# A shared expert woven into attention: whole rounds in the odd steps, and no piece ahead of the odd projections

**Trace summary.** The page is one execution under the profiler, slowest core; times in us unless marked ns, Lnnn a source line. Parts: engine busy times, 40 slices in busy tenths (PEclk is TensorE's granted clock), DMA queues, the critical chain, the costliest instruction groups (busy, mean ns, idle before and its releaser), DMA issues.

```text
span 605.2 us, 10905 instructions
## 1 busy us (share of the span) xinstructions
PE 554.8 (92%) x3360; PEld 420.1 (69%) x3361; DVE 282.4 (47%) x871; ACT 220.7 (36%) x656; POOL 149.9 (25%) x189
## 2 busy tenths in 40 slices
PE   5598999999999999998885899999999999999993
PEld 3487778777887777776673566776666667766663
DVE  1234435666556675666667133433333344333331
ACT  1144444433444444433320233333333333333331
POOL 0000000041226222250575022222222222222222
PEclk9789878999999999999867899999999999999997
DMA  6600232331233301000923333334333433443321
GB/s 230 171 10 23 64 98 97 97 92 59 71 115 111 121 19 30 13 23 25 251 60 83 89 74 83 78 85 96 85 79 78 84 79 78 92 90 84 78 42 17
DMA packets 41191, 49.28 MB, mean 81 GB/s; under 512 B 5458, under 2 KB 32776, under 8 KB 41032
## 3 DMA queue, kind: packets, MB, share of 16 engines
q1 hardware_dynamic: 32302, 41.80, 23.7%
q0 software_dynamic: 7744, 6.40, 7.5%
q10 hardware_dynamic: 1114, 0.68, 0.4%
HBM read 35.78 MB, written 12.98 MB: 81 GB/s over the span
## 4 chain that ended last, share of the span: by engine, by line
PE 75%; DVE 13%; issue 3%; POOL 2%; DMA 2%; ACT 2%; SPq 1%; POOLq 0%; DVEq 0%; ACTq 0%
PE ps L661 15%; PE ps L684 12%; PE ps L669 9%; PE ps L495 6%; PE ps L545 5%; PE ps L532 5%; PE ps L675 4%; PE ps L536 4%; PE ps L449 3%; PE ps L485 3%; PE ps L394 2%; DVE rows L1063 1%; DVE ubuf L1082 1%; PE ps L510 1%; DMA cst<-in_consts 1%
## 5 line engine op out<-in xcount | busy, mean ns | idle before, releaser
L661 PE MATMUL ps<-w,xT 128*128 x288 | 104.8, 487 | 0.9 <-ACT xT L876 0.9
L969 POOL DMA_INDIRECT acc<-yout,idx x36 | 56.5, 1568 | 195.6 <-DVE meta L1378 97.5
L1366 DVE TENSOR_SCALAR ubuf<-ps 128x384 f32<-128x384 f32 x72 | 39.9, 554 | 132.1 <-PE ps L669 132.1
L684 PEld LDWEIGHTS ps<-wdn,hTs 128*128 128x128 f32 x432 | 69.2, 190 | 20.0 <-issue 20.0
L684 PE MATMUL ps<-wdn,hTs 128*128 x432 | 79.8, 335 | 0.7 <-ACT hTs L870 0.7
L870 ACT COPY hTs<-ps 128x384 f32<-128x384 f32 x72 | 34.4, 479 | 110.3 <-PE ps L675 110.3
L661 PEld LDWEIGHTS ps<-w,xT 128*128 128x128 f32 x288 | 49.2, 190 | 20.5 <-issue 1.1
L903 POOL TENSOR_TENSOR st<-st,cst 114x1 f32<-114x1 f32 x32 | 6.3, 198 | 209.6 <-DVE st L1058 140.0
L669 PE MATMUL ps<-wtail,xT 64*128 64x384 f32 x288 | 56.2, 508 | 0.0
L785 ACT ACTIVATE prob<-ps,smx 114x114 f32<-114x114 f32 x192 | 50.4, 400 | 1.2 <-DVE smx L1036 1.2
L532 PE MATMUL ps<-x2p,wsh 128*128 128x228 f32 x192 | 47.7, 372 | 0.0
(11 more groups left out here) (163 smaller groups left out, 854.5 us busy)
## 6 DMA issues: line engine op xcount, KB each, us to landing
wtail<-in_w SPq DMA_DIRECT2D x72, 192.0 KB, 3.1
w<-in_w SPq DMA_DIRECT2D x16, 384.0 KB, 4.0
wdn<-in_w SPq DMA_DIRECT2D x8, 576.0 KB, 6.5
xs<-filler SPq DMA_DIRECT2D x8, 485.0 KB, 6.7
xin<-xs SPq DMA_DIRECT2D x36, 97.0 KB
w<-in_patches SPq DMA_DIRECT2D x1, 1332.0 KB, 10.9
acc<-hsum SPq DMA_DIRECT2D x12, 85.5 KB
h<-in_txt SPq DMA_DIRECT2D x15, 57.8 KB
```

Of the source, the lines that this page charges most:

```text
L661: mm(ps[:, 2 * up + half, 0:HALF], xT[s][:, 0, :], w13[:, e, at:at + HALF], start=True, stop=False)
L684: last = mm(ps[:, 6, 0:D], hT[half][:, k, :], wdn[:, e, kk * D:(kk + 1) * D], start=(kk == 0), stop=(kk == I // P - 1))
L969: pool.indirect_dma_start(acc[:, :], bass.IndirectOffsetOnAxis(idx[s][:, 0:1], 0), yout[s][:, :], None, compute_op=ALU.add).then_inc(y_out ...
L1366: V.tensor_scalar(ubuf[half][:, 0:HALF], ps[:, 2 + half, 0:HALF], -LIMIT, LIMIT, ALU.max, ALU.min)\
```

**Starting point.**

- time, median of 3 runs: 613.21 us (610.35 to 615.91)
- profiled execution: its own time: 607.07 us
- profiled execution: span: 605.2 us
- mean granted TensorE clock: 0.953
- busy: PE, PEld: 554.8 us (92%), 420.1 us (69%)
- busy: DVE, ACT, POOL: 282.4 us (47%), 220.7 us (36%), 149.9 us (25%)
- PE busy from 220 to 280 us (attention): 57.90 of 60.00 us
- PE busy from 320 to 600 us (routed experts): 266.77 of 280.00 us

**Task.**

```python
def _expert(xf, W1, W2, W3):                      # W1, W3: 192 x 768, W2: 768 x 192
    gate = jnp.minimum(xf @ W1, LIMIT)
    up = jnp.clip(xf @ W3, -LIMIT, LIMIT)
    return jax.nn.silu(gate) * up @ W2

h = concat([patch_embedding(x), txt], axis=1)     # 16 x 114 x 192
h = h + attention(layernorm(h))                   # 12 heads of 16, gated LoRA of 8 experts on q, k, v
x2 = layernorm(h)
scores = sqrt(softplus(x2 @ gate_w)); top 2 of (scores + gate_bias), weights normalised
h = h + _expert(x2, w1s, w2s, w3s) + sum over the top 2 of weight * _expert(x2, w1[e], w2[e], w3[e])
```

**Modification.** Rounds 1 and 2 of a pair, and all three rounds of the last pair, are now issued in one piece each: full-height products of the first half, the 64-row products of both halves, full-height products of the second half. Round 1 moves wholly to its place behind `transpose_x2` of the odd step, round 2 wholly to its place behind `transpose_hg` of the odd step. The second image's down projection is cut into blocks 0 and 1, ahead of the projection of the even step, and blocks 2 to 5 at its old place in the odd step. Nothing stands between `transpose_o` and `project` in an odd step, nor in the first even step that has a pair. Round 0 keeps its two pieces. Only TensorE's program is changed.

```diff
--- before.py
+++ after.py
@@ -520,32 +520,51 @@
                 last.then_inc(rank_ps, 1)
 
 
-            def shared_in(p, r, c):
+            def shared_in(p, r, c=None):
                 k = ROUNDS * p + r
-                if c == 0 and k >= 1:
+                if c != 1 and k >= 1:
                     before = k if k <= ROUNDS * (PAIRS - 1) else k - 1
                     pe.wait_ge(act_done, before)
                     pe.wait_ge(gs_done, min(before, ROUNDS * (PAIRS - 1)))
                     pe.wait_ge(clip_done, before)
-                at, to = (2 * r + c) * P, slice(c * N2, (c + 1) * N2)
-                for up in range(2):
-                    mm(bank(up_banks(k)[up])[:, to], wsh[:, up * I + at:up * I + at + P], x2p[p % 2][:, 0, :],
-                       start=True, stop=False)
-                for up, done in ((0, g_ps), (1, u_ps)):
-                    part = slice(up * PP, (up + 1) * PP)
-                    last = mm(bank(up_banks(k)[up])[:, to], wst[part, at:at + P], x2p[p % 2][part, 1, :], start=False, stop=True)
-                    if c == 1:
-                        last.then_inc(done, 1)
-
-            def shared_down(p, m):
-                pe.wait_ge(hh_done, ROUNDS * (p + 1))
-                if m == 0 and p >= 1:
-                    pe.wait_ge(sum_done, 2 * p)
-                for kk in range(I // P):
+
+                def whole(c, first):
+                    at, to = (2 * r + c) * P, slice(c * N2, (c + 1) * N2)
+                    for up, done in ((0, g_ps), (1, u_ps)):
+                        last = mm(bank(up_banks(k)[up])[:, to], wsh[:, up * I + at:up * I + at + P], x2p[p % 2][:, 0, :],
+                                  start=first, stop=not first)
+                        if c == 1 and not first:
+                            last.then_inc(done, 1)
+
+                def halves(c, first):
+                    at, to = (2 * r + c) * P, slice(c * N2, (c + 1) * N2)
+                    for up, done in ((0, g_ps), (1, u_ps)):
+                        part = slice(up * PP, (up + 1) * PP)
+                        last = mm(bank(up_banks(k)[up])[:, to], wst[part, at:at + P], x2p[p % 2][part, 1, :],
+                                  start=first, stop=not first)
+                        if c == 1 and not first:
+                            last.then_inc(done, 1)
+
+                if c in (0, None):
+                    whole(0, True)
+                    halves(0, False)
+                if c is None:
+                    halves(1, True)
+                    whole(1, False)
+                elif c == 1:
+                    whole(1, True)
+                    halves(1, False)
+
+            def shared_down(p, m, blocks=range(I // P)):
+                if blocks[0] == 0:
+                    pe.wait_ge(hh_done, ROUNDS * (p + 1))
+                    if m == 0 and p >= 1:
+                        pe.wait_ge(sum_done, 2 * p)
+                for kk in blocks:
                     last = mm(bank(out_bank(p))[0:N, m * D:(m + 1) * D],
                               hidden_of(p, kk // 2)[:, kk % 2, m * N:(m + 1) * N], wdns[:, kk * D:(kk + 1) * D],
                               start=(kk == 0), stop=(kk == I // P - 1))
-                if m == 1:
+                if m == 1 and kk == I // P - 1:
                     last.then_inc(y_ps, 1)
 
             def step(n):
@@ -561,7 +580,7 @@
                 if n >= 1:
                     transpose_x2(n - 1)
                 if shared and odd:
-                    shared_in(p, 1, 1)
+                    shared_in(p, 1)
                 elif shared and p >= 1:
                     shared_down(p - 1, 0)
                 elif not shared:
@@ -572,7 +591,7 @@
                     logits(n - 1)
                 transpose_p(n, 0)
                 if shared and odd and p >= 1:
-                    shared_down(p - 1, 1)
+                    shared_down(p - 1, 1, range(2, I // P))
                 elif shared and not odd:
                     shared_in(p, 0, 0)
                 elif not shared:
@@ -582,7 +601,7 @@
                 if n + 1 < B:
                     transpose_hg(n + 1)
                 if shared and odd:
-                    shared_in(p, 2, 0)
+                    shared_in(p, 2)
                 elif shared:
                     shared_in(p, 0, 1)
                 else:
@@ -595,10 +614,8 @@
                 if n - 3 in LAST_OF:
                     pe.wait_ge(rank_copied, LAST_OF[n - 3] + 1)
                 transpose_o(n)
-                if shared and odd:
-                    shared_in(p, 2, 1)
-                elif shared:
-                    shared_in(p, 1, 0)
+                if shared and not odd and p >= 1:
+                    shared_down(p - 1, 1, range(2))
                 project(n)
 
             embed0()
@@ -636,15 +653,12 @@
             logits(B - 1)
             for m in range(2):
                 shared_down(z - 1, m)
-            shared_in(z, 0, 0)
-            shared_in(z, 0, 1)
+            shared_in(z, 0)
             pe.wait_ge(pT_done, 2 * B)
-            shared_in(z, 1, 0)
-            shared_in(z, 1, 1)
+            shared_in(z, 1)
             pe.wait_ge(rank_copied, last)
             rank(last)
-            shared_in(z, 2, 0)
-            shared_in(z, 2, 1)
+            shared_in(z, 2)
             for m in range(2):
                 shared_down(z, m)
 
```

**Effect.** New time over old: 1.0153, so slower.

The changed kernel took 621.88 us (median of 20 runs) beside 610.23 us for the kernel before (20 runs): ratio 1.0153, 95% interval 1.0122 to 1.0184. It is slower, and outside the range.

What follows compares the result with a forecast made beforehand. TensorE was taken to set the pace through attention and the shared expert, so only its instruction order counted. The sum -4.7 + 3.2 + 1.5 = 0 gave about 613.0 us, between 608.0 and 617.5.

Steps and rivals of the forecast that it cites:

- -4.7 + 3.2 + 1.5 = 0: Us saved by merged rounds, added by odd projections waiting for oT, and added by round 1 ending later.
- the price of round 1's late end: Steps with routing work: round 1 ends 1.2 us later, TensorE loses some 0.6 us in four steps, 1.5 counted.
- the two early steps: Steps with nothing ahead of the projection before the change; they waited 0.9 us together, 0.45 each, for oT.
- seven times, 3.2 us counted: Six odd steps and the first even one: projection waits for ScalarE's copy of oT, 0.45 us each.
- the 0.2 to 0.33 us given: Saving per merged round from one 64-row part instead of two; seventeen rounds give 3.5 to 5.5 us, 4.7 taken.
- The slower rival: Round 1's late clip and activation delay exponentials and xh about 1 us every odd step; near 619.5 us; over-1%-slower chance 0.09.

**Why the prediction was wrong.**

**The main cause.** The change leaves TensorE idle for 1.4 to 1.6 us, six times, waiting for VectorE, and behind most of these waits its granted clock falls from 2.4 to 1.2 GHz for 3.4 to 17 us. The waits are for xh (the input of a small transpose, three times) and for hsum (the residual sum, three times). With nothing changed but five redundant products put into each of these waits, 1.2% of the kernel's time came back (ratio to the kernel before 1.003 instead of 1.0153, about 7.5 of 9.3 us). Over eight attention steps TensorE took 136.4 us before, 150.8 us in the profiled execution after the change, and 140.0 us with the waits filled, at full clock throughout: 3.6 us are the waits' own length less what the merges save, 10.8 us are the clock. That execution was longer than most. With the waits for xh and hsum taken away by another order of VectorE's instructions, TensorE's program untouched, the ratio was 0.9965 (0.9913 to 1.0018). Span times (1 - clock) went from 602.8 x 0.040 = 24 us in the fastest run before to 614.3 x 0.058 = 36 us in the fastest after. This rises by as much as the span, though it is an upper bound, since idle time within a half-rate stretch costs nothing extra.

The Trainium skill, "TensorE: Matmul & The Clock Gate", section "What's actually happening", says that a gate passes half or all of the clock pulses by how busy the array has been of late. The traces agree in the main: between 100 and 280 us the clock was 1.00 before, 0.95, 0.85 and 0.97 by thirds after, and 1.00 again with the long waits filled; but not every long wait was followed by a fall.

**The step that failed: the clock was left out of the sum.** The prediction added up terms as if every microsecond of TensorE's work kept its length, -4.7 + 3.2 + 1.5 = 0. It had read that TensorE was busy almost without a gap, and put what longer gaps do to its rate at nothing, without a reason. Measured, the filled waits gave back about 7.5 of the 9.3 us lost.

**The second step that failed: the price of round 1's late end.** Round 1 of the shared expert, issued in one piece, ends later, and VectorE waits for it before it clips the result. It was seen that VectorE stands in order behind the round and that xh comes late in steps with routing work; it was priced at 0.6 us in each of four steps, of which 1.5 us were counted, with no reason given for less than 2.4. Measured: the wait grew from 0.45 to 1.39 us in three steps, 2.9 us in all. VectorE's chain from the clip to xh is 5.36 us in both kernels, so the whole delay of 1.3 us (the wait ahead of the clip went from 0.36 to 1.68 us) passes on, while TensorE came only about 0.4 us later. That VectorE's order is what makes xh late is shown: with the softplus run ahead of the clip, during the wait for the round, the waits for xh vanished.

**A cost not seen at all: the even projection.** The piece of 1.47 us ahead of the projection of an even step became 0.65 us of down products. In the three steps where VectorE places rows ahead of the residual, TensorE had been waiting 0.7 us for hsum; now it waits 1.54 to 1.60 us, 2.6 us more in all. The prediction looked for the price of shorter work only at the odd projection. The wait for rt behind the last step, not in the sum either, grew from 1.25 to 2.50 us. An estimate from all these rows is -3.7 + 3.4 + 2.9 + 2.6 + 1.25, some 6 us, where the prediction's sum was 0, before the clock is counted.

**What held.** A projection with nothing ahead of it waits 0.43 us for oT, as forecast from the two early steps. It does so eight times, 3.4 us (forecast seven times, 3.2 us counted). Alone, with round 2 merged, it left the time as it was: ratio 1.0018 (0.9979 to 1.0057).

**Held in kind, sized too high.** A merged round saves 0.22 us, near the low end of the 0.2 to 0.33 us given; for the fourteen in the steps that is 3.1 us, and 3.7 us if the three behind them save as much, which was not measured, where 4.7 was counted. The Trainium skill, "TensorEngine Tiling (Array Packing)", section "Key Properties", says that a change of tiling mode drains TensorE. The trace agrees in direction: the merged round, with one stretch of 64-row products instead of two, took 2.72 us instead of 2.94 us.

**The slower rival was the better forecast.** It named the late clip and xh and gave 619.5 us, that is 1% over 613.2; but it blamed exponentials and every odd step. The long waits stand only in steps with routing work, and in the profiled execution the rate of the work behind them cost more than the waits. As the clock was not in its sum either, its nearness to the measured ratio is in part luck.

**What stays open.** Not every long wait is followed by a fall: in the profile of the changed kernel four of six were, and with the softplus ahead of the clip and the residual ahead of the placing of rows on VectorE three waits of 1.76 to 2.13 us for rows were followed by none. One profile each does not tell why. The split between waits and clock over the whole kernel is open as well: the rows give some 6 us of the 9.3 to the waits less the merges, while the filling gives 7.5 back. The filled kernel was granted a somewhat higher clock than the kernel before (0.964 beside 0.960 in the fastest runs), so its ratio of 1.003 makes the waits look cheaper than they are. How much belongs to the late xh and how much to hsum is open too: with only the softplus moved the ratio was 1.0048 (1.0004 to 1.0092), with only the residual moved 1.0102 (1.0011 to 1.0193). The kernel before has falls of its own: between 60 and 95 us its clock fell twice, behind waits of 0.31, 0.83 and 0.46 us in a row and behind one of 1.12 us, some 14 us at the half rate in all. The first of these falls comes at 61 to 63 us in every profile and lasts until 66 us in three of them and until 78 to 89 us in the others, the changed kernel's among them. In the kernel with only the softplus moved, the clock was down again from 88 to 109 us. So single profiles differ by some microseconds for reasons that were not taken apart.

**What to carry to other kernels.**

In a kernel where one engine is busy 96% of the time, moving its work so that an idle 0.5 us becomes 1.5 us is priced twice: by the wait, and by what the granted clock does behind it. In the one profiled execution of the changed kernel the second was the larger part. Before work is taken from in front of a join, list the joins behind it that already show a short wait: each can grow by up to what is taken away. And where an in-order helper waits for a piece that will end later, look for work of its own that can go ahead of that wait; here that was three calls, moved within VectorE's program, and the time was again that of the kernel before, within the interval (0.9913 to 1.0018).

**What was not expected of the hardware.**

Adding work to TensorE made the kernel faster: some 1.36 us of redundant products in each of the long waits, with the results of other engines no earlier, moved the ratio to the kernel before from 1.0153 to 1.003. At the lower clock products took nearly twice as long: four instructions of 228 columns took 1.75 us instead of 0.95 us.
